# The tap planes of a spatial gate: from nine float32 rows to float16 high and low parts on all partitions

### What does this kernel compute?

```python
def _L0_conv_ref(x, weight, A_w, se_w1, se_w2):
    w = weight * A_w
    a = sigmoid(conv3x3(relu(conv3x3(x, se_w1)), se_w2))   # se_w1: 64 -> 16 channels, se_w2: 16 -> 1
    return conv3x3(x, w) * a
x = x + _L0_conv_ref(_gn(x), ...)
t = _to_tokens(x)
t = t + attention(_ln_t(t))
t = t + experts(_ln_t(t))
```

### What does the change do?

The weights `wz2` now put out every plane twice, for two parts, in partitions `64 r + 16 q + tap` (r the part, q the quarter). One ScalarE instruction takes all 128 partitions into float16 (`zhi`). One VectorE instruction then writes `pc - zhi` in the 64 partitions of part 1 and `pc` itself, rounded, in those of part 0 (`z_parts` is 0 or -1), padded, as float16 into `zt`. Each of the nine transfers reads eight partitions of `zt`, and writes two rows of the 18 of `zsh`. The gate matmul takes 18 float16 rows in place of 128 float32 rows of which nine hold data. ScalarE does its second instruction behind the casts of the attention norm. TensorE waits for the first split before it writes the last turned tokens into `pc[0]`. The new weights are built in `prepare_conv`, behind a wait for all constants.

```diff
-        ones_tap = sb("ones_tap", [P, C])
+        ones_tap = sb("ones_tap", [2 * TAPS, C], F16)
...
-        zpad = sb("zpad", [TAPS, PW * PW])
-        zsh = sb("zsh", [P, H * PW])
+        zhi = [sb(f"zhi{i}", [P, CK], F16) for i in range(2)]
+        zt = sb("zt", [P, 2 * CROWS, PW], F16)
+        z_parts = sb("z_parts", [P, 2])
+        wz2 = sb("wz2", [P, 2, 4, SE])
+        zsh = sb("zsh", [2 * TAPS, (PW + 1) * PW], F16)
...
-        def take_taps(eng, copy, c, st):
-            zi = zpad[:].rearrange("t (h w) -> t h w", h=PW)
-            eng.wait_ge(z_done, c.n * 2 + st + 1)
-            wait(eng, zsh_loaded, c.n * 16 * TAPS)
-            for q in range(4):
-                r = 1 + q * 2 * CROWS + st * CROWS
-                copy(zi[:, r:r + CROWS, 1:W + 1],
-                     pc[st][q * SEP:q * SEP + TAPS, 0:CK].rearrange("t (h w) -> t h w", h=CROWS)).then_inc(zpad_done, 1)
...
             def shift_taps(c):
-                sp.wait_ge(zpad_done, (c.n + 1) * 8)
+                sp.wait_ge(z_split, (c.n + 1) * 2)
                 for tap in range(TAPS):
-                    off = (tap // 3) * PW + tap % 3
-                    sp.dma_start(zsh[tap:tap + 1, 0:H * PW - 2], zpad[tap:tap + 1, off:off + H * PW - 2]
-                                 ).then_inc(zsh_loaded, 16)
+                    off = (2 - tap // 3) * PW + 2 - tap % 3
+                    sp.dma_start(zsh[tap:2 * TAPS:TAPS, off:off + H * PW].rearrange("r (q n) -> r q n", q=4),
+                                 zt[tap:P:SE].rearrange("q h w -> q (h w)")).then_inc(zsh_loaded, 16)
...
-            def taps(c):
-                take_taps(act, lambda out, src: s.activation(out, src, ACT.Copy), c, 0)
+            def plane_high(c, st):
+                act.wait_ge(z_done, c.n * 2 + st + 1)
+                wait(act, z_split, (c.n - 1) * 2 + st + 1)
+                s.activation(zhi[st][:], pc[st][:, 0:CK], ACT.Copy).then_inc(z_hi, 1)
...
                     se_relu(c, 0)
-                    taps(c)
+                    plane_high(c, 0)
                 if a is not None:
                     ln_high(L, first)
                 if c is not None:
                     se_relu(c, 1)
                 if a is not None:
                     ln_high(L, last)
+                if c is not None:
+                    plane_high(c, 1)
                 if a is not None:
                     ln_turn(L, 1, split2[a.par], range(NCK))
...
+                prep(v.memset(z_parts[0:C, :], 0.0))
+                prep(v.memset(z_parts[C:P, :], -1.0))
+                dve.wait_ge(all_loaded, 32)
+                prep(v.tensor_copy(wz2[:], wz.rearrange("p (q t) -> p q t", q=4)[:, :, 0:SE].unsqueeze(1)
+                                   .to_broadcast([P, 2, 4, SE])))
                 v.memset(mark[:], 0.0).then_inc(conv_ready, 1)
...
-            def taps(c):
-                take_taps(dve, v.tensor_copy, c, 1)
+            def split_planes(c, st):
+                dve.wait_ge(z_hi, c.n * 2 + st + 1)
+                wait(dve, zsh_loaded, c.n * 16 * TAPS)
+                rows = "p (h w) -> p h w"
+                v.scalar_tensor_tensor(out=zt[:, st * CROWS:(st + 1) * CROWS, 1:W + 1],
+                                       in0=zhi[st][:].rearrange(rows, h=CROWS), scalar=z_parts[:, 0:1],
+                                       in1=pc[st][:, 0:CK].rearrange(rows, h=CROWS), op0=ALU.mult, op1=ALU.add
+                                       ).then_inc(z_split, 1)
...
                 if c is not None:
-                    taps(c)
+                    split_planes(c, 0)
+                    split_planes(c, 1)
                 if a is not None:
                     router(a)
...
-                mm(pc[st][:, 0:CK], wz, relu_sb[st][:], start=True, stop=True).then_inc(z_done, 1)
+                mm(pc[st][:, 0:CK], wz2[:].rearrange("p r q t -> p (r q t)"), relu_sb[st][:], start=True, stop=True).then_inc(z_done, 1)
...
-                zv = zsh[:].rearrange("p (h w) -> p h w", h=H)
+                zv = zsh[:].rearrange("p (h w) -> p h w", h=PW + 1)
                 for h in range(2):
-                    r = h * H // 2 + ck * CROWS
+                    r = 1 + h * H // 2 + ck * CROWS
                     last = mm(pgate[ck % 2][h * C:(h + 1) * C, 0:CK], ones_tap[:],
-                              zv[:, r:r + CROWS, 0:W], start=True, stop=True)
+                              zv[:, r:r + CROWS, 2:W + 2], start=True, stop=True)
...
-                    conv(c, 1, {2: when(a, lambda: turn_tokens(*turn2, [NCK - 1])), 7: when(a, logits, a)})
+                    def turn_last():
+                        pe.wait_ge(z_split, c.n * 2 + 1)
+                        turn_tokens(*turn2, [NCK - 1])
+                    conv(c, 1, {2: when(a, turn_last), 7: when(a, logits, a)})
...
-                        pe.wait_ge(zpad_done, (c.n + 1) * 8)
+                        pe.wait_ge(z_split, (c.n + 1) * 2)
                         conv(c, 3)
```

More of the change, by code:

```diff
@@ L269, in build @@
         z_done = sem("z_done")
-        zpad_done = sem("zpad_done")
+        z_hi = sem("z_hi")
+        z_split = sem("z_split")
         zsh_loaded = sem("zsh_loaded")
@@ L418, in _ @@
                 g.memset(xp[p][:], 0.0).then_inc(pool_ready, 1)
-            g.memset(zpad[:], 0.0).then_inc(pool_ready, 1)
+            g.memset(zt[:], 0.0).then_inc(pool_ready, 1)
             g.memset(zsh[:], 0.0).then_inc(pool_ready, 1)
```

### What does the profiler show before the change?

The page is one execution under the profiler, slowest core; times in us unless marked ns, Lnnn a source line. Parts: engine busy times, 40 slices in busy tenths (PEclk is TensorE's granted clock), DMA queues, the critical chain, the costliest instruction groups (busy, mean ns, idle before and its releaser), DMA issues.

```text
span 828.2 us, 19183 instructions
## 1 busy us (share of the span) xinstructions
PE 678.6 (82%) x7096; PEld 417.8 (50%) x7096; DVE 509.3 (61%) x1188; ACT 437.5 (53%) x779; POOL 248.2 (30%) x379
## 2 busy tenths in 40 slices
PE   0465879599988998799889998799889988995695
PEld 0232555455654656365555565465555555554342
DVE  7544536575677656575668657675677566554653
ACT  0304355556555665566556665565566655655342
POOL 5105142515243332414251423331351425112000
PEclk9996579899999999799999999799999999996699
DMA  6314022302051205012141205111411200100011
GB/s 171 81 27 96 1 43 42 83 2 43 6 120 40 43 2 124 3 41 43 30 95 41 42 6 120 43 22 23 86 39 40 43 8 1 41 2 0 1 40 39
DMA packets 6514, 36.68 MB, mean 44 GB/s; under 512 B 1504, under 2 KB 1504, under 8 KB 5392
## 3 DMA queue, kind: packets, MB, share of 16 engines
q1 hardware_dynamic: 5136, 28.96, 16.5%
q0 software_dynamic: 1280, 6.42, 3.3%
HBM read 21.19 MB, written 6.42 MB: 33 GB/s over the span
## 4 chain that ended last, share of the span: by engine, by line
PE 53%; DVE 18%; ACT 10%; issue 8%; POOL 7%; SPq 1%; DMA 1%; DVEq 0%; POOLq 0%; ACTq 0%
PE pz L1269 9%; PE py L1249 6%; PE pt L1124 5%; PE pc L1249 5%; PE pc L1081 4%; PE pc L1112 4%; ACT split L565 3%; POOL res L451 3%; PE pt L1042 2%; DVE hg L954 2%; PE pc L1276 2%; PE pb L1276 2%; PE pz L1042 2%; PE pt L1101 2%; PE pc L1090 2%
## 5 line engine op out<-in xcount | busy, mean ns | idle before, releaser
L607 ACT ACTIVATE hid<-pz 128x392 f32<-128x392 f32 x256 | 126.0, 499 | 119.5 <-PE pz L1269 118.5
L1269 PE MATMUL pz<-split,w 128*128 128x392 f16 x512 | 134.0, 345 | 25.1 <-DVE hg L954 25.1
L458 POOL TENSOR_TENSOR split_tok<-xln,split_tok 98x512 f16<-98x512 f32 x64 | 73.1, 1167 | 150.0 <-ACT split_tok L556 150.0
L954 DVE TENSOR_TENSOR hg<-pb,hid 128x392 f32<-128x392 f32 x128 | 72.2, 564 | 56.3 <-ACT hid L607 53.5
L439 POOL TENSOR_TENSOR xp<-xf,xp 64x784 f16<-64x784 f32 x30 | 48.5, 1647 | 145.1 <-ACT xp L518 145.1
L954 DVE TENSOR_TENSOR hg<-pc,hid 128x392 f32<-128x392 f32 x128 | 72.1, 564 | 29.8 <-ACT hid L607 28.3
L1269 PEld LDWEIGHTS pz<-split,w 128*128 128x128 f16 x512 | 37.1, 101 | 79.5 <-DVE hg L954 56.7
L451 POOL TENSOR_TENSOR res<-res,cg 128x392 f32<-128x392 f32 x32 | 31.6, 1017 | 123.0 <-DVE cg L894 123.0
L1249 PE MATMUL pc<-hg,all 128*64 128x392 f32 x256 | 59.0, 541 | 10.0 <-DVE hg L954 10.0
L575 ACT ACTIVATE expk<-pt 98x512 f32<-98x512 f32 x64 | 37.3, 596 | 49.0 <-PE pt L1124 49.0
L804 DVE TENSOR_REDUCE ss<-sq 98x8 f32<-98x512 f32 x64 | 42.9, 682 | 27.5 <-ACT sq L547 27.5
(11 more groups left out here) (206 smaller groups left out, 1298.9 us busy)
## 6 DMA issues: line engine op xcount, KB each, us to landing
xf<-in_x SPq DMA_DIRECT2D x16, 784.0 KB, 8.5
res<-in_x SPq DMA_DIRECT2D x16, 392.0 KB, 11.1
out_y<-t POOLq DMA_DIRECT2D x16, 392.0 KB, 4.6
xs<-xp SPq DMA_DIRECT2D x8, 420.5 KB, 4.0
xs<-xp SPq DMA_DIRECT2D x8, 413.2 KB, 5.7
zsh<-zpad SPq DMA_DIRECT2D x72, 12.7 KB
all<-in_pack SPq DMA_DIRECT2D x1, 907.5 KB, 12.1
all<-in_pack SPq DMA_DIRECT2D x1, 544.0 KB, 12.8
```

The costliest lines, as they stand in the source:

```text
L458: g.tensor_tensor(split_tok[:, t, C:P], xln[:, t, :], split_tok[:, t, 0:C], ALU.subtract).then_inc(done, 1)
L607: s.activation(hid[j % 2][:], pz[j % 2][:, 0:CK], ACT.Gelu, scale=1.0 / (TS * WS)).then_inc(h_act, 1)
L954: v.tensor_tensor(hg[j % 4][:], pw[j % 2][:, 0:CK], hid[j % 2][:], ALU.mult).then_inc(hg_ready, 1)
L1269: last = mm(pz[j % 2][:, 0:CK], w1_16[:, part, p, :], split2[m.par][:, o:o + CK], start=(part == 0), stop=(part == 1))
```

### What were the times without the change?

| | |
|---|---|
| median of 3 runs | 825.19 us (823.03 to 829.13) |
| profiled execution, own time | 830.06 us |
| its span | 828.2 us |
| mean granted TensorE clock | 0.93 |
| busy: TensorE, VectorE, ScalarE, GpSimd | 678.6, 509.3, 437.5, 248.2 us |
| idle of TensorE before the gate matmuls, on the transfers into `zsh` | 14.5 us in 8 waits, longest 5.5 us |
| last of the constants: issued, to landing | at 3.29 us, 12.8 us |
| first group norm statistics on VectorE | from 15.64 us |
| first image: gated products of the first three chunks | at 62.85, 64.16, 65.47 us |

### What happened to the run time?

New time over old: 0.990, so faster.

The changed kernel takes 818.07 us (median of 4 runs, 815.91 to 819.34) against 824.18 us (823.03 to 829.13): a ratio of 0.990, with a 95% interval of 0.9862 to 0.9938, or 5 to 11 us. The ratio is not the quotient of the two medians, which is 0.993; the 6.1 us between the medians lie inside the interval.

What follows compares the result with a forecast made beforehand. No engine was taken as full; a chain of waits through the second Relu, logits, router and gated products set the pace. Seven passes gave 5.6 us, with the prologue about 7.5 off 825: 818 us expected, range 810 to 824.

Steps and rivals of the forecast that it cites:

- the sum: Whole launch: seven passes at 0.8 us, 5.6 us, with the prologue's net gain about 7.5 us off 825.
- Second Relu 1.1 us earlier: Second squeeze convolution, steady pass: one 0.50 us ScalarE instruction replaces four copies of 2.03 us; TensorE's 0.68 us wait goes.
- GpSimd's low parts: Token turning before the logits: they start as much earlier as the Relu, about 1.1 us, so turning does not wait.
- The gate side is off the path: Before the last experts: TensorE's 1.19 us wait vanishes, but it then waits for gated products, which come after the router.
- The gate steps lose half their passes: TensorE's four gate steps per steady pass, 0.7 to 0.88 us each, lose half their passes, off the path.
- Prologue: 1 us lost to the constants, 3 us won at the gate: First image: VectorE waits for constants until about 16.1 us, losing some 1 us; four gate steps give back some 3.
- The way to slower: Transfers land some 3 us later each pass; all eight images pay 1.5 us, about 835 us; chance of slower 0.10.

### Why was the prediction right, and where it missed?

The change made the launch 6 us faster, 818.07 against 824.18 us, and the forecast was 818 us. That the two agree to 0.1 us is partly luck: the sum left out a term of about 2.3 us, and the median of the kernel before was 826.3 us, not 824.18, in 23 later runs. The main cause is the one that was forecast: ScalarE's four copies of nine partitions, 2.03 us, became one whole-tile instruction of 0.50 us, and they stood ahead of the second Relu, which TensorE waited for in the middle of a convolution. From there logits, router and gated products follow without slack. In each of seven passes the first gated product came 0.66 to 0.76 us earlier behind the squeeze convolution, 5.2 us together. Cutting the one instruction into four again gave back 0.75 us per pass and took the launch to 821.57 us; taking three of the four copies out of the old kernel, and nothing else, gained 0.71 us per pass (its launch, 822.68 us, is not clear of the old kernel's by its time alone).

Point by point:

- *Second Relu 1.1 us earlier, 0.68 us of TensorE's idle time gone, the chain 0.7 to 0.9 us earlier, seven passes, 5.6 us.* It came 1.19 us earlier, the idle time went, and the sum was 5.2 us. Only about 0.75 of the 1.19 us per pass reached the products: TensorE is now busy almost without a gap from the squeeze convolution to the logits, so a still earlier Relu should gain little there (argued, not tried).
- *GpSimd's low parts (what the float16 casts of the attention norm leave over) start as much earlier, so the turning of the tokens on TensorE does not wait for them.* They start 1.08 us earlier, but their four instructions took 5.19 us instead of 4.49, as they now overlap VectorE's normalisation, which slowed from 2.46 to 3.43 us. TensorE now waits 0.10 us for them, and the last turned block came only 0.36 us earlier; the logits still came 0.74 us earlier, as a wait of 0.33 us ahead of them went too.
- *The gate side is off the path: TensorE gets there sooner and then waits.* This is the step that missed. Most of it is slack: TensorE now waits 0.59 us for the sigmoid and 1.29 us for the gated products, and three times the gate matmuls cost nothing. But it starts the last experts, and behind them the centring of the new tokens, 1.18 us after the first gated product instead of 1.84. The stretch from that product to the next squeeze convolution went from 63.68 to 63.30 us at full clock, and only kernels with the new gate side have that. With the gate matmuls issued five times, TensorE's wait was used up and the stretch was back at 63.77 us (in one pass at full clock; the launch itself took 833.12 us, and the granted clock fell behind the gate in five of its eight images). Over six passes that is about 2.3 us that the sum left out, an estimate that takes every pass to gain the 0.38 us of those at full clock.
- *The gate steps lose half their passes.* A step went from 0.71 to 0.19 us, nearly three quarters less; most of that is in the slack.
- *Prologue: 1 us lost to the constants, 3 us won at the gate.* The statistics began 1.31 us later and the first gated product came 2.02 us earlier, so the sum was close. The price of the wait was not. GpSimd's zeroing of the planes ended at 10.62 us instead of 12.50, and VectorE finished its weights at 12.9 us instead of 15.6, so the wait took 3.8 us that the change would otherwise have had; with the weights built behind the group norm the launch took 813.68 us.
- *The way to slower: the narrower transfers land later, and the gate waits for them.* They did not: issuing the nine took 5.12 us instead of 6.39, the first image's gate, the only one that still waits for them, began 6.5 us behind the first issue instead of 8.3, and the steady passes no longer wait.

The terms add up to 5.2 + 2.3 + 2.0 = 9.5 us, inside the interval of 5 to 11 us but above the 6.1 us between the medians. Against the 826.3 us of the later runs the difference would be 8.2 us, an estimate across two series. The rest is not settled. Passes below full clock scatter by more than these terms: in the last five passes the stretch from the first gated product to the next squeeze convolution took 63.7 to 68.9 us before and 63.3 to 68.3 after.

### What carries over to other kernels?

An evacuation's price was set here by its instructions more than by its partitions: four copies of nine partitions took 2.03 us, one instruction of 128 took 0.50, and the saving counts where the next instruction of that engine's program is waited for. Work on another engine beside that chain, here nearly three quarters off the gate steps and a vanished wait for transfers, is worth only what reaches the next meeting point, so look for the wait that takes its place. When new constants are derived in a prologue, build them behind the work that does not need them.

### What did the runs show of the hardware?

VectorE and GpSimd slowed each other when their two-input instructions overlapped. Before, VectorE's normalisation ended as GpSimd's subtractions began; after, the two ran side by side. VectorE before, and then after:

```profile
304.19 2.46 DVE L809 TENSOR_TENSOR xln<-xc,root 98x504 f32<-98x504 f32 x4
```

```profile
297.68 3.43 DVE L822 TENSOR_TENSOR xln<-xc,root 98x504 f32<-98x504 f32 x4
```

GpSimd before, and then after:

```profile
306.64 4.49 POOL L458 TENSOR_TENSOR split_tok<-xln,split_tok 98x512 f16<-98x512 f32 x4 [13.22 <-ACT split_tok L556]
```

```profile
299.17 5.19 POOL L450 TENSOR_TENSOR split_tok<-xln,split_tok 98x512 f16<-98x512 f32 x4 [12.13 <-ACT split_tok L552]
```

VectorE's loss lies in the last of its four instructions, which took 1.64 us instead of 0.68 and ended 0.54 us behind the end of GpSimd's first. The Trainium skill, "SBUF — State Buffer", "Who interferes with whom", states that a VectorE instruction with two SBUF inputs contends with a GpSimd instruction that reads SBUF. The trace agrees: 2.46 us became 3.43, and 4.49 became 5.19. The same section says of VectorE in a 2-port perf mode, which a cast can enter, that whichever of the two engines issues first has the shared ports for its whole instruction and the other is fully blocked. A cast of VectorE in the prologue that took 2.49 us, against 0.46 before, fits that: it began behind a GpSimd zeroing and ended at 10.94 us, just after the zeroing, which ended at 10.62.

The issue of one transfer took less time in another shape of the same bytes: one row of 12.7 KB from one partition took 662 ns (median of 72), eight partitions of 1.6 KB into two rows 517 ns. Why was not tried. The rows give the least, median and longest issue in ns, before and then after:

```profile
L392 SPq DMA_DIRECT2D zsh<-zpad x72: 654/662/840, 52.4 to 678.5; - x72
```

```profile
L384 SPq DMA_DIRECT2D zsh<-zt x72: 505/517/703, 53.2 to 665.2; - x72
```

TensorE's granted clock fell in the kernel with five times the gate matmuls: the engine had been busy 13.35 of 13.5 us when it went from 1.00 to 0.54, about the lower level of 1.2 GHz, for the 3.7 us of the next convolution. It fell there in five of eight images, and in none with three times the matmuls. The changed kernel was as busy between 370 and 384 us, 14.00 of 14.00 us, and kept 1.00 there; so why the clock fell stays open.
